# A graph-attention kernel with eight slots for gathered rows, loops unrolled over eight items, and two raw-gathered items

### What is the reference?

```python
h = _layer_norm(x, ln1_w)
xl = (h @ lin_l_w.T + lin_l_b).reshape(n, h_heads, c)
xr = (h @ lin_r_w.T + lin_r_b).reshape(n, h_heads, c)
e = (edge_attr @ lin_edge_w.T).reshape(-1, h_heads, c)
src, dst = (edge_index[0], edge_index[1])
z = leaky_relu(xl[src] + xr[dst] + e, 0.2)
logits = einsum('ehc,hc->eh', z, att)
m = segment_max(logits, dst, num_segments=n)
num = exp(logits - m[dst])
den = segment_sum(num, dst, num_segments=n)
alpha = num / den[dst]
msg = xl[src] * alpha[..., None]
attn_out = segment_sum(msg, dst, num_segments=n).reshape(n, d) + attn_bias
x = x + attn_out
h2 = _layer_norm(x, ln2_w)
x = x + relu(h2 @ fc_w.T) @ proj_w.T
...
out = _layernorm(x_in + x)
```

### Which lines change?

The number of gather slots and of unrolled items, UN, goes from four to eight, and with it the slots of edg and gx, the items that are written out ahead of the loop (from 8 to 16) and the loop's body (from 4 to 8 items). The other tiles keep four slots through a new constant SL, so they are indexed by j % SL. px, the buffer of the first stage, now lies in two of the four slots of m32. RAW goes from 1 to 2: item 1 is also gathered from x and transformed in place, in five more raw batches. SyncE loads an item's edge lists earlier and runs its other loads 6, 7, 9 and 12 items behind them; drow, the destinations by row, has a load and a semaphore of its own. Several semaphores that each counted one link of a chain are merged into one that counts every link (a_norm_step, v_attn_step, v_cand_step, a_sel). The core of the diff:

```diff
--- before.py
+++ after.py
@@ -38,16 +38,17 @@
 LAST = -(-(E - (G - 1) * EG) // P)
 LAST_GROUPS = [(c0, min(n, LAST - c0)) for c0, n in GROUPS if c0 < LAST]
 LAST_HALVES = [(0, 8), (8, LAST - 8)]
-UN = 4
+UN = 8
+SL = 4
 NB = 3
 UP = 3
 BATCHES = 33
-RAW = 1
+RAW = 2
 PX = 6
 RAW_PARTS = [(c0, min(NB, CH - c0)) for c0 in range(0, CH, NB)]
 ALL_BATCHES = BATCHES + RAW * len(RAW_PARTS)
 NP = BATCHES * NB * P
-WT = 216
+WT = 224
 HID = 4 * D
 MAX_ROUNDS = -(-(G + N // P) // UN)
 MS = HC + 1
...
@@ -113,7 +114,6 @@
         cnt_f = sb("cnt_f", [P, 2, P])
         more_i = sb("more_i", [P, 1], I32)
 
-        px = sb("px", [P, PX, NB, D])
         rstd = sb("rstd", [P, ALL_BATCHES * NB])
         pst = sb("pst", [P, UP, NB, 6])
         pmv = sb("pmv", [P, UP, NB, 2])
@@ -123,11 +123,11 @@
         pf = sb("pf", [P, UP, NB, D])
 
         edg = sb("edg", [P, UN, 3, CW], I32)
-        drow = sb("drow", [P, UN, P], I32)
+        drow = sb("drow", [P, SL, P], I32)
         ea = sb("ea", [P, 2, EG])
         gx = sb("gx", [P, UN, CH, D])
         xrw = sb("xrw", [P, 2, 3, D], BF16)
-        xw = sb("xw", [P, UN, D])
+        xw = sb("xw", [P, SL, D])
         xq = sb("xq", [P, 2, D])
         xqt = sb("xqt", [P, P])
         xq_st = sb("xq_st", [P, 6])
@@ -138,15 +138,16 @@
         xres = sb("xres", [P, D])
         dl = sb("dl", [P, 2, CW], BF16)
         runf = sb("runf", [P, 2, P])
-        m16 = sb("m16", [P, UN, P, CW], BF16)
-        m32 = sb("m32", [P, UN, CH, P])
-        mt = sb("mt", [P, UN, CH * P], BF16)
+        m16 = sb("m16", [P, SL, P, CW], BF16)
+        m32 = sb("m32", [P, SL, CH, P])
+        px = m32[:, 2:4].rearrange("p s c n -> p (s c n)")[:, 0:PX * NB * D].rearrange("p (b j d) -> p b j d", j=NB, d=D)
+        mt = sb("mt", [P, SL, CH * P], BF16)
         zr = sb("zr", [P, CH, D])
         zl = sb("zl", [P, CH, D])
         lg = sb("lg", [P, 2, CH * H])
         scan = sb("scan", [P, P])
         vlast = sb("vlast", [P, CH, H])
-        vs = sb("vs", [P, UN, CH, 2 * H + 1], BF16)
+        vs = sb("vs", [P, SL, CH, 2 * H + 1], BF16)
         pen = sb("pen", [P, CH])
         cand_low = sb("cand_low", [P, CH, H])
         cand = sb("cand", [P, CH, H])
@@ -229,7 +230,8 @@
 
         idx_loaded = sems("idx_loaded", UN)
         ea_loaded = sems("ea_loaded", 2)
-        xw_loaded = sems("xw_loaded", UN)
+        xw_loaded = sems("xw_loaded", SL)
+        drow_loaded = sems("drow_loaded", SL)
         xq_loaded = sems("xq_loaded", 2)
         gathered = [sems(f"gathered{k}_", len(GROUPS)) for k in range(UN)]
         stored = sem("stored")
...
@@ -357,7 +357,6 @@
 
                 g = sp.value_load(item_i[0:1, 0, bass.ds(w, 1)], min_val=0, max_val=G - 1)
                 sp.dma_start(edg[:, j], edges[:, bass.ds(g, 1)].rearrange("p a k c -> p (a k) c")).then_inc(idx_loaded[j], 16)
-                sp.dma_start(drow[0:CH * H, j, :], dst_row[bass.ds(g, 1)].rearrange("a c e -> (a c) e")).then_inc(idx_loaded[j], 16)
 
             def xl_step(b, t, s, lo, hi):
 
@@ -386,49 +385,53 @@
 
             def step(w, j, r, lo, hi):
 
-                if lo <= 0 < hi:
-                    if not (isinstance(w, int) and w < UN):
-                        sp.wait_ge(v_last, done(w, UN))
+                if lo <= 6 < hi:
+                    s = j % 2
+                    if not (isinstance(w, int) and w < 8):
+                        sp.wait_ge(pe_xt, done(w, 8))
                         alone(sp, sp_passed)
-                        sp.wait_ge(v_diff, done(w, UN))
+                        sp.wait_ge(v_xst, done(w, 8))
                         alone(sp, sp_passed)
-                        sp.wait_ge(a_dl, done(w, UN))
+                    base = sp.value_load(item_i[0:1, 1, bass.ds(w - 6, 1)], min_val=0, max_val=N)
+                    sp.dma_start(xq[:, s], x[bass.ds(base, P), :]).then_inc(xq_loaded[s], 16)
+                    s = (j - 6) % SL
+                    if not (isinstance(w, int) and w < 6 + SL):
+                        sp.wait_ge(v_diff, done(w, 6 + SL))
                         alone(sp, sp_passed)
-                        sp.wait_ge(pe_z, done(w, UN, 4, 4))
+                    g = sp.value_load(item_i[0:1, 0, bass.ds(w - 6, 1)], min_val=0, max_val=G - 1)
+                    sp.dma_start(drow[0:CH * H, s, :], dst_row[bass.ds(g, 1)].rearrange("a c e -> (a c) e")).then_inc(drow_loaded[s], 16)
+                if lo <= 7 < hi:
+                    s = (j - 7) % 2
+                    if not (isinstance(w, int) and w < 9):
+                        sp.wait_ge(pe_z, done(w, 9, 4, 4))
                         alone(sp, sp_passed)
-                        load_edges(w, j)
-                    s = j % 2
-                    if not (isinstance(w, int) and w < 2):
-                        sp.wait_ge(pe_xt, done(w, 2))
+                    g = sp.value_load(item_i[0:1, 0, bass.ds(w - 7, 1)], min_val=0, max_val=G - 1)
+                    sp.dma_start(ea[:, s], ea_t[:, bass.ds(g, 1), :].rearrange("p a e -> p (a e)")).then_inc(ea_loaded[s], 16)
+                if lo <= 9 < hi:
+                    s = (j - 9) % SL
+                    if not (isinstance(w, int) and w < SL + 9):
+                        sp.wait_ge(v_y1, done(w, SL + 9))
                         alone(sp, sp_passed)
-                        sp.wait_ge(v_xst, done(w, 2))
+                    base = sp.value_load(item_i[0:1, 1, bass.ds(w - 9, 1)], min_val=0, max_val=N)
+                    sp.dma_start(xw[:, s], x[bass.ds(base, P), :]).then_inc(xw_loaded[s], 16)
+                if lo <= 0 < hi and not (isinstance(w, int) and w < UN):
+                    sp.wait_ge(v_last, done(w, UN))
+                    alone(sp, sp_passed)
+                    sp.wait_ge(a_dl, done(w, UN))
+                    alone(sp, sp_passed)
+                    sp.wait_ge(pe_z, done(w, UN, 4, 4))
+                    alone(sp, sp_passed)
+                    load_edges(w, j)
+                if lo <= 12 < hi:
+                    base = sp.value_load(item_i[0:1, 1, bass.ds(w - 12, 1)], min_val=0, max_val=N)
+                    sp.wait_ge(a_out, done(w, 12))
+                    alone(sp, sp_passed)
+                    if not (isinstance(w, int) and w == 12):
+                        sp.wait_ge(stored, (w - 12) * 16)
                         alone(sp, sp_passed)
-                    base = sp.value_load(item_i[0:1, 1, bass.ds(w, 1)], min_val=0, max_val=N)
-                    sp.dma_start(xq[:, s], x[bass.ds(base, P), :]).then_inc(xq_loaded[s], 16)
-                if lo <= 1 < hi:
-                    s = (j - 1) % 2
-                    if not (isinstance(w, int) and w < 3):
-                        sp.wait_ge(pe_z, done(w, 3, 4, 4))
-                        alone(sp, sp_passed)
-                    g = sp.value_load(item_i[0:1, 0, bass.ds(w - 1, 1)], min_val=0, max_val=G - 1)
-                    sp.dma_start(ea[:, s], ea_t[:, bass.ds(g, 1), :].rearrange("p a e -> p (a e)")).then_inc(ea_loaded[s], 16)
-                if lo <= 3 < hi:
-                    s = (j - 3) % UN
-                    if not (isinstance(w, int) and w < UN + 3):
-                        sp.wait_ge(v_y1, done(w, UN + 3))
-                        alone(sp, sp_passed)
-                    base = sp.value_load(item_i[0:1, 1, bass.ds(w - 3, 1)], min_val=0, max_val=N)
-                    sp.dma_start(xw[:, s], x[bass.ds(base, P), :]).then_inc(xw_loaded[s], 16)
-                if lo <= 6 < hi:
-                    base = sp.value_load(item_i[0:1, 1, bass.ds(w - 6, 1)], min_val=0, max_val=N)
-                    sp.wait_ge(a_out, done(w, 6))
-                    alone(sp, sp_passed)
-                    if not (isinstance(w, int) and w == 6):
-                        sp.wait_ge(stored, (w - 6) * 16)
-                        alone(sp, sp_passed)
-                    sp.dma_start(out[bass.ds(base, P), :], ob[:, (j - 6) % 2]).then_inc(stored, 16)
-
-            n_items = items(sp, step, 7)
+                    sp.dma_start(out[bass.ds(base, P), :], ob[:, j % 2]).then_inc(stored, 16)
+
+            n_items = items(sp, step, 13)
             sp.wait_ge(stored, n_items * 16)
             alone(sp, sp_passed)
 
@@ -458,7 +461,7 @@
 
 
             def gathers(w, j, r, groups=GROUPS):
-                pool.wait_ge(idx_loaded[j], in_slot(r, j, 0, UN, 32))
+                pool.wait_ge(idx_loaded[j], in_slot(r, j, 0, UN, 16))
                 if not (isinstance(w, int) and w < UN):
                     pool.wait_ge(v_msg, done(w, UN))
                 rows = x if isinstance(w, int) and w < RAW else xl_tab
...
@@ -705,14 +708,13 @@
             def normalise(k, ready, at, rows, to, signal):
 
                 act.wait_ge(*ready)
-                nc.scalar.activation(neg2[:, k:k + 1], mv2[:, k, 0:1], ACT.Copy, scale=-1.0).then_inc(a_neg[k], 1)
-                nc.scalar.activation(ln_v[:, k:k + 1], mv2[:, k, 1:2], ACT.Ln, bias=eps_t[:]).then_inc(a_ln[k], 1)
-                act.wait_ge(a_ln[k], at)
```

(102 more changed lines are left out.)

8 lines of the change are left out of this document (3 added, 5 removed).

### What does the profiler show before the change?

One profiled execution on the slowest core, in us unless ns is written; L12 is line 12 of the kernel. 1 busy time (PEld: TensorE's weight loads), 2 busy tenths in 40 slices (PEclk: granted clock), 3 DMA queues, 4 the chain that ended last, 5 costly groups with the idle time before them and its releaser, 6 DMA issues.

```text
span 2068.8 us, 64602 instructions
## 1 busy us (share of the span) xinstructions
PE 1903.8 (92%) x20476; PEld 1819.7 (88%) x20476; DVE 1899.2 (92%) x5740; ACT 1545.0 (75%) x3811; POOL 1498.1 (72%) x1578
## 2 busy tenths in 40 slices
PE   7689999999999999999999999999999999999996
PEld 6589999889999988998989989988898899899986
DVE  8789999999999999999999999999999999999995
ACT  4467777777777777777777777777777777777774
POOL 4477777777777777777777777777777777777770
PEclk9899999999999999999999999999999999999997
DMA  7544443333333333344444443444444443333330
GB/s 224 157 123 121 121 120 119 121 121 122 122 121 119 118 116 117 120 121 121 121 122 122 121 122 120 121 121 121 121 121 121 121 122 121 119 115 118 118 116 15
DMA packets 155978, 250.66 MB, mean 121 GB/s; under 512 B 51696, under 2 KB 116336, under 8 KB 155936
## 3 DMA queue, kind: packets, MB, share of 16 engines
q1 hardware_dynamic: 105920, 147.62, 23.3%
q0 software_dynamic: 50016, 102.53, 17.0%
HBM read 236.18 MB, written 13.83 MB: 121 GB/s over the span
## 4 chain that ended last, share of the span: by engine, by line
POOL 64%; issue 23%; DVE 6%; PE 4%; DMA 1%; ACT 1%; SPq 1%; POOLq 0%; DVEq 0%; ACTq 0%
POOL gx L471 64%; PE pag L574 1%; DVE lg L927 1%; PE pz L551 1%; DVE pst L888 1%; DVE zl L921 1%; DMA xl_tab<-pf 1%; DVE pf L865 1%; PE pz L560 1%; DVE pz L908 0%; PE pz L553 0%; DVE zl L914 0%; ACT mt L727 0%; DVE pmv L877 0%; PE pch L619 0%
## 5 line engine op out<-in xcount | busy, mean ns | idle before, releaser
L471 POOL DMA_INDIRECT gx<-xl_tab,edg x1549 | 1477.1, 954 | 498.4 <-issue 471.7
L551 PE MATMUL pz<-w_e,ea 128*128 128x128 f32 x3126 | 558.2, 284 | 28.8 <-DMA gx<-xl_tab,edg 25.0
L551 PEld LDWEIGHTS pz<-w_e,ea 128*128 128x128 f32 x3126 | 441.9, 193 | 47.2 <-issue 45.4
L758 ACT ACTIVATE m<-m 128x1792 f32<-128x1792 bf16 x112 | 399.8, 3570 | 0.0
L703 ACT ACTIVATE zr<-pz 128x512 f32<-128x512 f32 (+1 forms) x447 | 241.1, 539 | 195.8 <-DVE pz L908 112.8
L574 PE MATMUL pag<-msg,m 128*128 128x136 f32 x3126 | 385.3, 282 | 0.7 <-DVE msg L1088 0.7
L574 PEld LDWEIGHTS pag<-msg,m 128*128 128x128 f32 x3126 | 373.5, 192 | 1.0 <-DVE msg L1088 1.0
L553 PE MATMUL pz<-gx,ident 128*128 128x128 f32 x1792 | 347.9, 276 | 0.0
L560 PE MATMUL pz<-xrw,mt 128*128 128x128 bf16 x4689 | 336.4, 220 | 0.0
L914 DVE SCALAR_TENSOR_TENSOR zl<-pz,zr 128x512 f32<-128x512 f32 (+1 forms) x447 | 274.6, 614 | 58.1 <-ACT zr L703 58.1
L560 PEld LDWEIGHTS pz<-xrw,mt 128*128 128x128 bf16 x4689 | 301.8, 98 | 5.5 <-ACT mt L727 0.2
(11 more groups left out here) (160 smaller groups left out, 3006.5 us busy)
## 6 DMA issues: line engine op xcount, KB each, us to landing
ea<-ea_t_in SPq DMA_DIRECT2D x112, 896.0 KB
gx<-xl_tab,edg POOLq DMA_INDIRECT x1549
xq<-x_in SPq DMA_DIRECT2D x112, 64.0 KB
xw<-x_in SPq DMA_DIRECT2D x112, 64.0 KB
out_rows<-ob SPq DMA_DIRECT2D x112, 64.0 KB
px<-x_in SPq DMA_DIRECT2D x33, 192.0 KB, 3.7
xl_tab<-pf SPq DMA_DIRECT2D x33, 192.0 KB, 3.2
drow<-dst_row_in SPq DMA_DIRECT2D x112, 56.0 KB
```

Of the source, the lines that this page charges most:

```text
L471: pool.indirect_dma_start(out=gx[:, j, c, :], out_offset=None, in_=rows, in_offset=bass.IndirectOffsetOnAxis(ap=edg[:, j, 0, c:c + 1], axi ...
L551: pe.matmul(pz[:, q % 2, k], ea[:, (j - 1) % 2, (c0 + k) * P:(c0 + k + 1) * P], w_e[:], start=k == 0, stop=False)
L758: nc.scalar.activation(m32[:, (j - 1) % UN], m16[:, (j - 1) % UN].rearrange("p n c -> p c n")[:, 0:CH], ACT.Copy).then_inc(a_m32, 1)
```

### How long did it take before?

| | before |
|---|---|
| time, median of 3 runs | 2069.72 us (2067.39 to 2071.23) |
| profiled execution, its own time | 2070.83 us |
| span of its profile | 2068.8 us |
| mean granted TensorE clock | 0.989 |
| PE busy | 1903.8 us (92%) |
| DVE busy | 1899.2 us (92%) |
| ACT busy | 1545.0 us (75%) |
| POOL busy | 1498.1 us (72%) |
| gathers, L471 POOL | x1549, 954 ns mean, 1477.1 us busy |
| idle before the gathers | 498.4 us, of it 471.7 us "issue" |
| chain that ended last | POOL 64%, issue 23%, DVE 6%, PE 4% |

### What did the forecast say?

GpSimd was taken as the limit after some 17 items, by 0.35 us per item. Of 17.5 us saved, 14.4 were given back, leaving 3 us gained (equally 15 x 0.35 - 2): 2066.5 us, range 2048 to 2073.

### What happened to the run time?

The kernel now needs 1.8% more time.

| | before | after |
|---|---|---|
| time, median of 4 runs | 2069.89 us (2067.39 to 2071.23) | 2105.34 us (2102.61 to 2111.14) |
| ratio | | 1.0176, 95% interval 1.0153 to 1.0200 |
| span of the profile | 2068.8 us | 2109.4 us |
| mean granted TensorE clock | 0.989 | 0.973 |
| first and last message (msg on DVE) | 120.01 and 2048.22 us | 126.91 and 2089.41 us |

The changed kernel is 1.8% slower. The forecast was 2066.5 us, with a range of 2048 to 2073. The profiled execution of the changed kernel is its slowest of the four, 2111.14 us, so its trace holds some 6 us more than the median does.

The account below looks back on a forecast made before the run.

Parts of the forecast that it names:

- the longer loop was priced at nothing: Loops of all engines: longer unrolling and merged semaphores were put at no cost, as GpSimd's gaps showed no loop boundary.
- The lead that is used up: GpSimd's gathers: 19.5 us more lead lasts about 15 items longer, and collisions with VectorE's compare give back 14.4 us.
- GpSimd's 17.5 us: GpSimd's path: item 1's 14 gathers run in the idle time before 73 us, which takes 17.5 us off it.
- The switch from 17.1 to 17.5 us per item: Point where GpSimd becomes the limit: after some 17 items before the change, about 15 items later with it.
- The start of the pipeline: Engines' start: five added raw parts on VectorE, 7.8 us, charged at only 2 us because VectorE waits 2.28 us for xq.

### Why was the prediction wrong?

**The step that failed: the longer loop was priced at nothing.** The prediction saw no gap at the loop's boundary in GpSimd's gathers and took that for all engines. But GpSimd's loop holds 14 gathers per item, and TensorE's far more. The window of 140 us of the kernel before in which eight items pass (columns: stretch, length, busy time and count of PE, PEld, DVE, ACT and POOL, granted clock, DMA share, GB/s):

```profile
580.00:720.00 140.00, 131.42 (x1444) 126.25 (x1443) 131.25 (x385) 107.78 (x267) 105.87 (x113) 1.00 0.40 121
```

These are 1444 matmuls and 1443 weight loads, 361 instructions per item: about 1444 for four items and 2887 for eight. With four, the profile of before has 20 and 22 packets on the two instruction queues in the whole run, and from 300 to 1900 us none: its table of DMA queues for that window (queue, packets, MB, share of the engines' time) has the two data queues alone.

```profile
q1 hardware_dynamic: 77456, 109.58, 22.4%
q0 software_dynamic: 40864, 83.77, 17.9%
```

With eight there are 192 and 227. The same table of the changed kernel for the stall from 481.75 to 485.15 us, and for the round of eight items from there to the end of the next stall at 627.79, has:

```profile
q8 instruction: 1, 0.02, 1.9%
```

```profile
q8 instruction: 14, 0.23, 0.6%
q14 instruction: 17, 0.14, 0.3%
```

At each of the 11 returns to the start of the body TensorE stalls for 3.3 to 3.8 us (35.7 us in ten of them), and each of these stalls has one packet on q8. ScalarE stands there for up to 4.9 us, part of it because it waits for TensorE's scores. Eleven intervals between messages grow from 17.12 to about 22 us, 54.1 us in all, and that is the main cause of the slower time. A part is paid back: the intervals between two returns are mostly of 17.12 us where before they are of 17.50, 20.0 us in all. With the first message 6.9 us later, 6.9 + 54.1 - 20.0 = 41.0 us, against 41.2 measured from last message to last message of the two profiled executions.

Three measurements carry it. With TensorE's loop alone doubled in the kernel before, and nothing else of the change, the kernel took 2122.07 us against 2072.22 us, with 12 stalls of 5.6 us at the 12 returns. With all loops doubled it took 2127.35 us. And the full change with 104 of its 112 items written out in line, so that no engine goes back, took 2085.38 us and had no interval of 21 us or more, though 165 and 146 instruction packets still came in. So in these kernels the jump back waits, and code that runs straight on does not. Each of the 12 stalls with TensorE's loop alone doubled holds one packet of its instruction queue too, as the 11 of the full change do. What the last 2 us of each stall are spent on is not seen: they have no such packet.

The Trainium skill, page "Runtime: NRT & Kernel Launch", section "Instruction fetch mechanics", says that TensorE holds 2048 instructions and the other engines 512, that they are refilled in blocks of 256 while the engine runs straight on, and that a taken branch to a block outside the current window of two blocks has to wait for a DMA. An estimate by its figures: the 14 packets of a round of eight items are 3584 instructions, waits and register work included, so eight items do not fit into 2048, and four, 1792, do. The runs agree with that figure: few packets with four items, many with eight, and a stall of TensorE at returns only. They do not agree with a window of two blocks, 512 instructions, as the limit for TensorE: a body of four items is longer than that too, and it runs from 300 to 1900 us without one instruction packet and without such a stall. From the packets, 3.18 MB in 194 on the queue that carries TensorE's instructions are 16.4 KB each, and the page has blocks of 16 KiB.

**The lead that is used up: right in kind.** The prediction said that GpSimd's 17.5 us would not be kept, because a gather that falls into VectorE's bf16 compare takes 1.61 instead of 0.94 us, so that GpSimd makes only 13 gathers per 17.12 us while the other engines run freely. The trace of the full change shows it: the long gather comes at 166.48 and at 183.60 us, 17.12 us apart, 0.30 us behind the start of the compare. The switch from 17.1 to 17.5 us per item was forecast about 15 items later. It came 18 items later (after 33 intervals instead of 15) in the kernel with its items written out, where no engine stalls at a return. Two readings of the kernel before were slightly off and moved little: the switch there comes after 15 items, not some 17, and the items behind it take 17.50 us, not 17.44. In the change as made it did more harm than forecast: the engines run at 17.12 us between two stalls and at about 142 / 8 = 17.8 us on average, so GpSimd keeps colliding all the way to the end. A gather takes 990 ns on average instead of 954, the 1535 gathers from the table 1519.2 us, and the last begins at 2060.58 us instead of 2020.85. 75 gathers take 1.5 us or more, against 14 before, the last of them at 365.04 us, and 38 with the items written out. So the stalls slow the engines and, through these collisions, also hold GpSimd at its slow pace. From item 62 on, a group of eight takes 143.1 to 145.4 us where 141.4 to 142.9 was usual, since TensorE now waits for gathers as well. In the kernel before TensorE waits for gathers 93 times, and nearly all gathers take 0.94 or 0.95 us there; that these waits keep the compare off the gathers is a reading of the two timelines, and no run separated it.

The Trainium skill, page "SBUF — State Buffer", section "SBUF: two separate sides", says that VectorE in a two-port mode locks GpSimd out of a shared port pair, so that it cannot write descriptors. The trace agrees with such a block: the gather that begins at 193.88 us in the kernel before, inside the compare, is 0.67 us longer than the others. No run here took the compare away, so this cause of the longer gather is argued from the times alone.

**The start of the pipeline: the delay was sized too small.** It was put at 2 us, since VectorE waited 2.28 us for xq anyway. Measured from first message to first message it is 6.9 us in the full change, 4.8 us with the items written out, and 4.4 us with the second raw item alone. VectorE's first operation of item 0 moved from 77.31 to 85.37 us, 8.1 us, and TensorE's first scores from 83.09 to 89.88, 6.8 us; between the two lie small steps on three engines. The wait for xq did not hide the raw parts, it only ended before they did. Of the 8.1 us only 1.3 were hidden, most of it in the 1.06 us that TensorE stood for ea before.

**What remains.** Without the stalls the change is still 13 us slower than before (2085.38 against 2072.22 us), where a few us faster were forecast. 4.8 us of it are the later first message. In the intervals GpSimd sets the pace from the 34th on, and there ten of them are of 18.4 to 20.4 us, 16.9 us over 17.5 in all. TensorE waited 1.1 to 1.4 us for gathered rows in each of them or at the end of the one before; before, waits of this kind were at most 0.5 us long. In the three longest, of 20.2 to 20.4 us, the granted clock was 0.92; in the five of 18.4 to 18.6 us it stayed at 1.00. Why GpSimd falls so far behind there is open, and so is the effect of eight slots with a single raw item, which was not tried. The second raw item with four slots was 7.9 us slower. In its trace, of the fastest execution, GpSimd stood 17.4 us for the first free slot and so lost its lead, and the first message came 4.4 us later; the rest of the 7.9 us is in no trace.

### What carries over to other kernels?

Before a loop's body is made longer, count the instructions of the engine that has most of them, not of the one that bounds the kernel, and look at the packets of the instruction queues. Here 20 packets in 26 rounds of four items stood against 194 in 13 rounds of eight on the queue of TensorE, and a window from the middle of the loop tells most: none in it with four items, 14 per round with eight. The engines need not have bodies of the same length: with TensorE's loop at eight items and all others at four the kernel ran. Whether a ring of eight slots pays with a body of four items on TensorE was not tried. And where two engines collide, the pace of one depends on how it stands against the other: a head start can be used up by the collisions that it makes possible.

### What was not expected of the hardware?

- Returning to the start of a loop of eight items (about 2887 recorded instructions on TensorE) cost TensorE 5.6 us per return in the kernel with only its loop doubled, and 3.6 us in the full change; with four items no such stall is in the profile. Each stall has one packet of 16.4 KB on TensorE's instruction queue. After each one the matmul pairs ran at the lower of the two clock levels, 0.63 us instead of 0.39.
- Straight code of 104 items brought 165 and 146 instruction packets in and showed no interval of 21 us or more.
- Where TensorE waited 1.36 us for gathered rows, the interval had a granted clock of 0.92 and took 20.35 us; where it waited 1.11 us, the clock was 1.00 and the interval 18.41 us. 93 shorter waits for gathers in the kernel before, none over 0.5 us, left the clock at 1.00 from 120 to 2000 us.
